# Expert tiles of a routed feed-forward layer: three products of rounded parts against one product in plain fp32

## What was changed

The weights stay in fp32 as loaded, and so do the tiles. Gone are the eight roundings of weights on ACT, the eight remainders on DVE and POOL, the two remainders of each tile on DVE, and six of the tile's nine products: gate and up is one fp32 product of 512 columns in place of three in fp32r, down is two fp32 products of 128 columns in place of six. ACT's two copies of a tile stay, without the rounding. Waits on remainders go too.

```diff
-    wff = at(J, 1, "wff", [P, E1, 2, 3 * HID], F32R)
-    wff_byte = region[J]
-    w_raw = nc.alloc_sbuf_tensor_at("w_raw", [P, E1, 2, 3 * HID], F32, offset=wff_byte)[:]
+    w_ff = at(J, 1, "w_ff", [P, E1, 3 * HID])
...
-    xh = several(2, R, 1, "xh", [P, P], F32R)
-    xl = several(2, R, 1, "xl", [P, P], F32R)
+    xt = several(2, R, 1, "xt", [P, P])
...
-    hh = several(2, R, 1, "hh", [P, HID], F32R)
-    hl = several(2, R, 1, "hl", [P, HID], F32R)
+    hT = several(2, R, 1, "hT", [P, HID])
...
         def tile_turned(t):
             w.wait_ge(xs_loaded[t % XS_RING], 16 * (t // XS_RING + 1))
             if t > 0:
-                w.wait_ge(*xs_lo.at(t - 1, "t"))
-                w.wait_ge(*xs_hi.at(t - 1, "t"))
+                w.wait_ge(*xs_copied.at(t - 1, "t"))
...
         def tile_gate(t):
-            w.wait_ge(*ff_lo.at(E1 // 2 - 1, "w"))
-            w.wait_ge(*ff_lo_dve.at(E1 // 2 - 1, "w"))
+            for n in range(E1):
+                w.wait_ge(ff_loaded[n], 16)
...
-            hi, lo = (wff[:, expert_of[t], i, 0:2 * HID] for i in range(2))
-            e.matmul(both, xh[t % 2], hi, start=True, stop=False)
-            e.matmul(both, xh[t % 2], lo, start=False, stop=False)
-            w.wait_ge(*xs_lo.at(t, "t"))
-            e.matmul(both, xl[t % 2], hi, start=False, stop=True).then_inc(*gated.up(t, "t"))
+            e.matmul(bank[1 + t % 2], xt[t % 2], w_ff[:, expert_of[t], 0:2 * HID], start=True, stop=True).then_inc(
+                *gated.up(t, "t"))
...
         def hidden_turned(t):
             w.wait_ge(*hidden.at(t, "t"))
             if t > 0:
-                w.wait_ge(*h_lo.at(t - 1, "t"))
+                w.wait_ge(*h_copied.at(t - 1, "t"))
...
         def tile_down(t):
-            hi, lo = (wff[:, expert_of[t], i, 2 * HID:3 * HID] for i in range(2))
-            w.wait_ge(*h_hi.at(t, "t"))
+            w.wait_ge(*h_copied.at(t, "t"))
             if t > 0:
                 w.wait_ge(*weighed.at(t - 1, "t"))
...
             for i in range(2):
-                c = col(i)
-                e.matmul(to, hh[t % 2][:, c], hi[:, :, c], start=i == 0, stop=False)
-                e.matmul(to, hh[t % 2][:, c], lo[:, :, c], start=False, stop=False)
-            w.wait_ge(*h_lo.at(t, "t"))
-            for i in range(2):
-                c = col(i)
-                ins_ = e.matmul(to, hl[t % 2][:, c], hi[:, :, c], start=False, stop=i == 1)
+                ins_ = e.matmul(bank[4][:, 0:P], hT[t % 2][:, col(i)], w_ff[:, expert_of[t], col(4 + i)], start=i == 0,
+                                stop=i == 1)
             ins_.then_inc(*downed.up(t, "t"))
...
-            weave(tile_due(g, 0, tile_rest), (norm_3, 5), (norm_1, 5), (choice, 6))
             weave(tile_due(g, 0, tile_dest), (norm_3, 2), (norm_1, 2), (choice, 2))
             weave(tile_due(g, 1, hide), (norm_3, 5), (norm_1, 5), (norm_2, 5), (choice, 6), (placing, 2))
-            weave(tile_due(g, 2, hidden_rest), (norm_3, 5), (norm_1, 5), (norm_2, 5), (choice, 6), (placing, 2))
...
-            if 0 <= g - PARTS < E1:
-                weight1(g - PARTS)
...
-            if 0 <= n < E1 and n % 2 == 0:
-                finish(split_part(n))
...
-            if 0 <= g - PARTS < E1 and (g - PARTS) % 2 == 1:
-                split_part(g - PARTS)
```

More of the change, by code:

```diff
@@ L428, in build @@
     xs_turned = signal("xs_turned", "t")
-    xs_hi, xs_lo = signal("xs_hi", "t"), signal("xs_lo", "t")
+    xs_copied = signal("xs_copied", "t")
     gated = signal("gated", "t")
     silued, hidden = signal("silued", "t"), signal("hidden", "t")
-    h_turned = signal("h_turned", "t")
-    h_hi, h_lo = signal("h_hi", "t"), signal("h_lo", "t")
+    h_turned, h_copied = signal("h_turned", "t"), signal("h_copied", "t")
     downed = signal("downed", "t")
@@ L1783, in cond_copied @@
                              bias=pcol[f"be_{i}"]).then_inc(*cond_act.up(0, f"T{i}"))
-        def weight1(n):
-            raw, hi, _ = part1(n)
-            w.wait_ge(ff_loaded[n], 16)
-            e.activation(hi, raw, ACT.Copy).then_inc(*ff_hi.up(n, "w"))
         def normalised_x(b):
@@ L1863, in tile_rounded @@
                 w.wait_ge(*gated.at(t - 2, "t"))
-            e.activation(xh[t % 2], bank[0][:, 0:P], ACT.Copy).then_inc(*xs_hi.up(t, "t"))
+            e.activation(xt[t % 2], bank[0][:, 0:P], ACT.Copy).then_inc(*xs_copied.up(t, "t"))
         def silu(t):
@@ L1870, in silu, with hidden_copied @@
             e.activation(sg[t % 2], bank[1 + t % 2][:, 0:HID], ACT.Silu).then_inc(*silued.up(t, "t"))
-        def hidden_rounded(t):
+        def hidden_copied(t):
             w.wait_ge(*h_turned.at(t, "t"))
@@ L1875, in hidden_rounded @@
                 w.wait_ge(*downed.at(t - 2, "t"))
-            e.activation(hh[t % 2], bank[6][:, 0:HID], ACT.Copy).then_inc(*h_hi.up(t, "t"))
+            e.activation(hT[t % 2], bank[6][:, 0:HID], ACT.Copy).then_inc(*h_copied.up(t, "t"))
         def result(t):
@@ L1924, in _ @@
             if t >= 0:
-                hidden_rounded(t)
+                hidden_copied(t)
             t = tile_at(g, 3)
```

39 lines of the change are left out of this document (5 added, 34 removed).

## What the kernel has to compute

```python
logits = xf @ router_w.T
routing = jax.nn.softmax(logits, axis=-1)
top_w, top_i = lax.top_k(routing, K)                  # K = 2 of E = 8
top_w = top_w / jnp.sum(top_w, axis=-1, keepdims=True)
...
g = jnp.einsum('nd,ehd->neh', xf, w_gate)             # d = 128, h = 256
u = jnp.einsum('nd,ehd->neh', xf, w_up)
h = jax.nn.silu(g) * u
y = jnp.einsum('neh,edh->ned', h, w_down)
out = jnp.einsum('ned,ne->nd', y, combine)
```

## Baseline

| | us |
|---|---|
| runs (3) | 908.64, 909.70, 903.24; median 908.64 |
| the profiled execution | 905.82 |
| its span, first to last instruction | 904.0 |
| PE busy | 745.2 (82%) |
| DVE busy | 701.2 (78%) |
| ACT busy | 549.0 (61%) |
| POOL busy | 532.8 (59%) |
| mean granted TensorE clock | 0.952 of full |

### One profiled run, no edit

How to read it: one execution, slowest core, us unless ns; L and a number is a source line. 1 busy time by engine, 2 the same in 40 slices (tenths; PEclk the granted TensorE clock), 3 DMA queues, 4 the chain that set the end, 5 groups by cost and what they waited for, 6 DMA issues and landing times.

```text
span 904.0 us, 13778 instructions
## 1 busy us (share of the span) xinstructions
PE 745.2 (82%) x3525; PEld 562.9 (62%) x3525; DVE 701.2 (78%) x1970; ACT 549.0 (61%) x1557; POOL 532.8 (59%) x484
## 2 busy tenths in 40 slices
PE   2122897999899999998899999987788888899991
PEld 1021664777677877776687677654445666788781
DVE  4798978888999899988979587775787775566762
ACT  5423444577577677776566586668766565466661
POOL 4927586593773965938556253845652775575551
PEclk9999999999999999999999999998779999699995
DMA  7799659940000000000010000141112221135325
GB/s 224 208 144 141 80 79 145 146 54 1 12 1 1 1 0 1 6 1 1 0 42 25 4 23 5 48 160 37 39 37 57 80 60 55 59 90 165 101 69 154
DMA packets 71552, 57.84 MB, mean 64 GB/s; under 512 B 5580, under 2 KB 65044, under 8 KB 71348
## 3 DMA queue, kind: packets, MB, share of 16 engines
q1 hardware_dynamic: 65396, 43.39, 27.1%
q0 software_dynamic: 6080, 13.58, 4.5%
HBM read 27.50 MB, written 29.44 MB: 63 GB/s over the span
## 4 chain that ended last, share of the span: by engine, by line
PE 47%; DVE 26%; issue 9%; POOL 8%; ACT 7%; DMA 2%; SPq 1%; DVEq 0%; POOLq 0%; ACTq 0%
POOL av_l L1956 6%; PE bank L543 5%; PE bank L625 5%; PE bank L626 5%; PE bank L632 4%; DVE z_l L1178 3%; DVE osum_l L1052 3%; ACT terms L1767 2%; POOL zl_l L1962 2%; PE bank L887 2%; PE bank L614 2%; PE bank L888 2%; PE bank L862 2%; PE bank L892 2%; PE bank L680 2%
## 5 line engine op out<-in xcount | busy, mean ns | idle before, releaser
L1962 POOL TENSOR_TENSOR zl_l<-z_l,zh_l 128x512 fp32r<-128x512 f32 x128 | 165.7, 1301 | 148.7 <-ACT zh_l L1717 148.5
L1767 ACT ACTIVATE terms<-bank,w_out_l 128x128 f32<-128x128 f32 x512 | 163.9, 499 | 89.6 <-PE bank L682 85.0
L1956 POOL TENSOR_TENSOR av_l<-sc_l,kd_l 128x512 f32<-128x512 f32 x124 | 150.4, 1244 | 47.2 <-ACT sc_l L1660 38.5
L625 PE MATMUL bank<-zh_l,wqkvhi_l 128*128 128x512 f32 x384 | 157.5, 410 | 1.7 <-ACT qT_l L1726 1.7
L626 PE MATMUL bank<-zh_l,wqkvlo_l 128*128 128x512 f32 x384 | 154.3, 402 | 0.0
L632 PE MATMUL bank<-zl_l,wqkvhi_l 128*128 128x512 f32 x384 | 112.5, 401 | 1.4 <-POOL zl_l L1962 1.4
L1178 DVE TENSOR_TENSOR z_l<-x0T_l,bank 128x512 f32<-128x512 f32 x128 | 86.9, 679 | 28.3 <-PE bank L614 24.8
L2016 POOL DMA_INDIRECT planes<-res_l,dest_l x78 | 75.9, 973 | 53.5 <-DVE dest_l L1497 30.0
L1717 ACT ACTIVATE zh_l<-z_l 128x512 fp32r<-128x512 f32 x128 | 85.2, 666 | 26.7 <-PE bank L632 20.1
L1052 DVE TENSOR_REDUCE osum_l<-av_l 128x32 f32<-128x512 f32 x128 | 82.7, 677 | 11.9 <-POOL av_l L1956 11.7
L625 PEld LDWEIGHTS bank<-zh_l,wqkvhi_l 128*128 128x128 f32 x384 | 73.7, 192 | 22.7 <-issue 6.8
(11 more groups left out here) (295 smaller groups left out, 1842.5 us busy)
## 6 DMA issues: line engine op xcount, KB each, us to landing
sorted<-zero_row SPq DMA_DIRECT2D x2, 8775.0 KB, 66.1
xs_l<-sorted SPq DMA_DIRECT2D x78, 65.0 KB, 1.9
parts_l<-planes SPq DMA_DIRECT2D x16, 256.0 KB, 4.4
w_raw<-in_w_ff SPq DMA_DIRECT2D x8, 384.0 KB, 6.7
xT_l<-in_xT SPq DMA_DIRECT2D x8, 256.0 KB, 4.2
x<-in_x_tok SPq DMA_DIRECT2D x1, 2048.0 KB, 10.3
out<-x SPq DMA_DIRECT2D x8, 256.0 KB, 2.4
planes<-res_l,dest_l POOLq DMA_INDIRECT x78, 2.2
```

The costliest lines, as they stand in the source:

```text
L625: e.matmul(bank[i], wqkv[0][:, k, i, :], zh[n % RING], start=k == 0, stop=False)
L1767: e.activation(terms[four // 2][:, :, n % 8], ob[:, col(i)], ACT.Copy, bias=0.0, scale=w_out[b % 2][:, j, n:n + 1]).then_inc(*out_act.up(b ...
L1956: e.tensor_tensor(dst, p, v, ALU.mult).then_inc(*av_made.up(av_count(b, n)[0], "av"))
L1962: e.tensor_tensor(zl[n % RING], z[n % 3], zh[n % RING].bitcast(F32), ALU.subtract).then_inc(*z_split.up(n, "z"))
```

## On the chip

Run time went down by 3.5%.

The changed kernel takes **875.58 us** (median of 4 runs, 874.79 to 877.00); before took 907.77 us (median of 4 runs beside it, 903.24 to 909.70). The ratio is 0.9651 with a 95% interval of 0.9622 to 0.9679: 3.5% faster, about 32 us. The forecast was 890 us with a range of 880 to 901. The direction was right; the gain was nearly twice what I said, and lies outside the range.

The account below looks back on a forecast made before the run. No single bound: ACT fullest from 595 to 640, PE and DVE alternating among condition blocks, PE's instruction supply where tiles run alone. Terms -1.7 - 8.0 - 4 - 2.5 - 0.5 = -16.7 from 905.82 give 889.1, forecast 890 us, range 880 to 901.

Parts of the forecast that it names:

- The tile's price: A tile alone on PE: 0.11 + 0.86 + 0.22 + 0.45 = 1.64 us, in place of 1.78.
- dear products: Rival: gate costs 1.05 and down 0.55, so a tile alone takes 1.93 us; total 903 us; chance 0.12.
- half clock in the last tiles: Rival: clock falls in the last 38 tiles, each then costing 3.28 us; 30 such tiles give 938 us; chance 0.03.
- four passes at the old pace: Rival: each pass of a down product costs 0.13 us, a tile alone 2.23; total 921 us; chance 0.03.
- 784 to 882: Stretch where tiles run alone, in two terms: -1.7 us to 808, then -8.0 us (-4 to -10.5).
- stall through SP: In 808 to 882, SP's chain of eight transfers makes PE stall: 0.5 us becomes 1.5.
- gaps that I left in: In 808 to 882, other small gaps that could not be named, kept in the sum at 1.5 us.
- 685 to 784: First 27 tiles among condition blocks: gains by DVE alone, -4 us, ends 0 and -9.
- eat most of the 0.6: In 685 to 784, small norm rows now behind hide take back most of the 0.6 us saved by removed remainders.
- 595 to 640: Stretch with the expert weights' roundings: ACT sheds 3.2 us of the chain, term -2.5 us (0 to -3.5).
- more gain than I see: Case of a larger gain than forecast, for instance if half clock in 640 to 685 goes; chance 0.05.
- The tail: After 882: one remainder and its wait go, shorter down product, less the longer gate; -0.5 us.

Follow-up runs that it names:

- b_norest: Kernel before, all nine products, but rounded parts replace the tiles' low parts, so DVE makes no tile remainders and PE does not wait for them; 890.17 us.
- a_weave: Changed kernel with empty steps where DVE's tile remainders stood, so 7 rows of a norm come ahead of hide again instead of 2; 875.85 us.
- a_wait: Changed kernel with each tile's two remainders back on DVE as dead work, and PE's four old waits on them; 891.08 us.
- a_rest: Changed kernel with each tile's two remainders back on DVE as dead work; PE does not wait for them; 885.08 us.
- a_fill: a_wait plus two to eight small products on PE, never read, ahead of each of eight waits; 888.07 us.
- c_split_warm: Changed kernel with all roundings and remainders of expert weights back as dead work, plus eighteen PE products that nobody reads; 877.99 us.
- a_spread: Changed kernel with 14 xs buffers instead of 10, and an addition's eight transfers issued two at a time every second step; 874.79 us.

## Afterwards

### Why the prediction was right and where it was wrong

**The tile's price: right.** 1.64 forecast, 1.63 measured, each of the four pieces within 0.01 us. The gate's 0.86 stands behind plain fp32 rows as it did in the earlier trace rows, so the dear products are refuted, and so are half clock in the last tiles (granted 1.00 from 787 to 851) and four passes at the old pace (2.23). Why the old tile took 1.78 was only half read: b_norest reaches 1.67 with all address rows. The Trainium skill, FP8 and Floating Point Precision, section TensorE Precision Notes, counts four passes for true fp32. The gate agrees (0.86, against 0.23 for one fp32r product of the same 512 columns), but the down product's 0.22 for 128 columns has to be set against what the old rows really cost there (0.11 to 0.13 each), not against a quarter of 0.23.

**784 to 882: right.** -1.7 and -8.0 were forecast; with the border at tile 28 they measure -2.5 and -8.7. The stall through SP was 2.06 us in place of 1.5, and the gaps that I left in, 1.5 us, were gone. The sum had a slip as well: the 62.3 hold no stall at all, so the whole 1.5 and not the growth of 1.0 was to be given back, which makes -7.5. The misses, 0.6 one way and 1.5 the other, partly cancel, so that the term came within 0.7 is in part luck.

**685 to 784: the wrong step.** I wrote that 18 of the norm's rows now stand behind hide, that this would "eat most of the 0.6", and took -4 from ends of 0 and -9; it was -12.0. a_weave shows that the order costs nothing that can be measured. The 7 us that I had worked out for the rows in the norms and choices were nearly right, 5.6 in the profiles (95.06 - 89.47; some of it clock, as a_rest has 6.6 us more half clock there). The second failure is the end of the range: I treated PE's 10.4 us of waits as another sight of the same delay, so they were not added. a_wait shows that they come on top, 6.0 us in the profile and 6 in the medians. And what comes behind a wait I did not price at all: the clock was 0.92 in a_wait, 0.99 in a_fill with 3.2 us less. The words that fail are "this stretch gains by DVE alone": PE's own rows took 9.2 us less, with 17.2 us of half clock before and 2.0 after. I had also said that PE's waits for DVE would total less than 10.4 us and be for hide; they total 7.7 to tile 27 and 10.3 to tile 28, most of it for onehot and hp, and say little about the gain. I had 0.93 for this stretch in front of me and wrote that PE's work is about the same "at equal clock". The sum made with the clock of before could not hold for a kernel in which the waits ahead of its falls were to go.

**595 to 640: the term mis-sized.** -2.5 forecast, -6.7 measured. The five roundings of 0.64 us were on the chain and are gone, as forecast; the rest of the term was wrong. The first sentence that fails is "DVE's and POOL's shares are off the chain and count nothing": DVE's remainder ahead of ol, which waited for a rounding, held this row back by 2.7 us in before (3.32 against 0.64 behind ACT's oh). The second is "Its neighbours on the chain are ACT rows too, so the gain should mostly hold", and with it the upper end of 3.5: the clock is left out of it. While ACT rounds, PE has less to do: it is busy 32.19 of 45 us in before and 28.85 of 38 in the changed kernel, which is 13 us of idle time against 9, at a granted clock of 0.88 against 0.95; and what fills this idle time holds the clock up (c_split_warm). In a rival I had named the half clock as something that could grow, and in the chances I gave 0.05 to "more gain than I see (the half clock of 640 to 685 could go)". That named the clock, but at a place where it did not move: in 640 to 685 it stayed, 0.74 before and after.

The chain of the changed kernel where before had the roundings (start, share of the time, row):

```profile
609.22 1.26 ACT terms L1718 x4
610.48 1.40 ACT pn_l L1748 x4
611.90 1.28 ACT L1684
```

No row of the expert weights is left, as forecast.

**The tail** gave 0.9 us for 0.5.

**What stays open.** How the 6.7 us of this one pair of profiles split into chain and clock. All but 0.1 of them lie ahead of h; 2.7 are DVE's wait ahead of ol, in which neither kernel has half clock, and of the rest the clock's part is some 1.4 by an estimate (6.4 us less of half clock ahead of h, at 0.22). But before's profile, 87.09, is the shortest of the six with this work, and in the mean the clock's part is larger. How much of the 12.0 us among the condition blocks is clock, between 3 and 7.6. And whether a version with the 2 us of a_spread and a steadier clock is faster in the mean: the scatter between runs hides it.

### What to carry to other kernels

When a change takes waits away from PE, price the clock too: read the granted clock of each stretch, see whether PE waits ahead of its falls, and give the stretch one sum at the old clock and one at full clock as the two ends. A row on the chain of one engine and the wait of another engine behind it are not one price told twice until a view shows that they overlap; where this is unknown, the far end of the range is their sum. A row that isn't on the chain of its own engine can still hold back the next one there, if it waits: look at what the engine has to issue ahead of each row of the chain. To find out whether a gain is clock or chain, put the removed work back and fill PE's idle time with a few products that nobody reads; read the price in a stretch that holds none of them, as they cost something where they stand.

### What the runs showed of the hardware that I had not expected

Half clock has different prices by place: 0.22 us for each us of it in the stretch up to the first gate (27 to 44 us of it bought back by eighteen products of 256 columns), 0.2 to 0.5 among the condition blocks (the least from a_fill, 3.2 us for 15.6 us less, which also had 80 PE rows more), and close to the full half where PE's array is the bound, as in before's tiles 27 and 28, whose gates lie 3.13 and 3.11 us apart. And kernels with the same program up to one row reached it between 592.9 and 598.8 us: a single profile's early stretch says nothing about a few us unless it is measured from a row that both kernels share.
